# Mixture-of-experts results: stored in tile order and gathered by token, instead of scattered per tile

## What was changed

Each tile's result is stored whole to `y_rows` at rows t*128 to t*128+127 by SyncE, with a plain DMA. GpSimd issues all 39 gathers of token rows first. When all 39 stores have landed, it issues 32 more indirect gathers, one for each block of 128 tokens and each choice, that fetch from `y_rows` the rows at the tokens' places (`place_i`) into the buffers that the loads filled. VectorE waits for each block of tokens by itself. The signs, the spare rows and the index operations for the scatter are gone.

```diff
-Y_ROWS = PICKS * T + NT * P
+Y_ROWS = NT * P
 ...
         @block.sync
-            for i in range(DEEP):
-                sync.wait_ge(given[i], 16 * len(range(i, NT, DEEP)))
-            for i in range(CH):
-                for k in range(PICKS):
-                    src = y_rows[k * T + i * BANK:k * T + (i + 1) * BANK, :].rearrange("(s b) f -> b s f", b=P)
-                    dst = back[k][:].bitcast(F32).rearrange("p k (s f) -> p (k s) f", f=F)[:, 4 * i:4 * i + 4, :]
-                    sync.dma_start(dst, src).then_inc(back_in[i], 16)
+            for t in range(NT):
+                sync.wait_ge(y_ok, t + 1)
+                sync.dma_start(y_rows[t * P:(t + 1) * P, :], y[t % DEEP][:]).then_inc(given[t % DEEP], 16)
 ...
         @block.gpsimd
-            def scatter(t):
-                pool.wait_ge(y_ok, t + 1)
-                if t == 0:
-                    pool.wait_ge(give_ok, 1)
-                pool.indirect_dma_start(out=y_rows, in_=y[t % DEEP][:], in_offset=None,
-                                        out_offset=bass.IndirectOffsetOnAxis(ap=give_i[:, t:t + 1].bitcast(U32), axis=0))\
-                    .then_inc(given[t % DEEP], 16)
-
-            for t in range(AHEAD - 1):
+            for t in range(NT):
                 gather(t)
-            for t in range(NT):
-                if t + AHEAD - 1 < NT:
-                    gather(t + AHEAD - 1)
-                scatter(t)
+            for i in range(DEEP):
+                pool.wait_ge(given[i], 16 * len(range(i, NT, DEEP)))
+            for s in range(S):
+                for k in range(PICKS):
+                    j = k * S + s
+                    pool.indirect_dma_start(
+                        out=back_rows[k][:, s, :], out_offset=None, in_=y_rows,
+                        in_offset=bass.IndirectOffsetOnAxis(ap=place_i[:, j:j + 1].bitcast(U32), axis=0))\
+                        .then_inc(back_in[s], 16)
 ...
         @block.vector
-            chain(dve.tensor_copy(second[:], p_tab[:, 0:TABLE]))
-            chain(dve.scalar_tensor_tensor(size[:], second[:], -1.0, second[:], ALU.mult, ALU.max))
-            dve.tensor_scalar(take_i[:], size[:], -1.0, 0.0, ALU.add, ALU.max).then_inc(take_ok, 1)
-            chain(dve.tensor_scalar(second[:], p_tab[:, 0:TABLE], 0.0, float(T), ALU.is_lt, ALU.mult))
-            chain(dve.tensor_single_scalar(empty[:], size[:], 0.0, op=ALU.is_equal))
-            chain(dve.tensor_tensor(empty[:], empty[:], spare[:], ALU.mult))
-            chain(dve.scalar_tensor_tensor(second[:], size[:], -1.0, second[:], ALU.add, ALU.add))
-            dve.tensor_tensor(give_i[:], second[:], empty[:], ALU.add).then_inc(give_ok, 1)
+            dve.tensor_scalar(take_i[:], p_tab[:, 0:TABLE], -1.0, 0.0, ALU.add, ALU.max).then_inc(take_ok, 1)
 ...
-            for i in range(CH):
-                dve.wait_ge(back_in[i], 16 * PICKS)
+            for s in range(S):
+                dve.wait_ge(back_in[s], 16 * PICKS)
                 for k in range(PICKS):
-                    src = back[k][:].bitcast(F32).rearrange("p k (s f) -> p (k s) f", f=F)
-                    for s in range(4 * i, 4 * i + 4):
-                        if k:
-                            dve.wait_ge(back_added, 8 * i + s % 4 + 1)
-                        dve.scalar_tensor_tensor(h[:, s, :], src[:, s, :], weight[k][:, s:s + 1], h[:, s, :],
-                                                 ALU.mult, ALU.add).then_inc(back_added, 1)
-                for s in range(4 * i, 4 * i + 4):
-                    dve.wait_ge(back_added, 8 * i + 5 + s % 4)
-                    stats.rows(dve, s)
+                    wait(dve, back_added, PICKS * s + k)
+                    dve.scalar_tensor_tensor(h[:, s, :], back_rows[k][:, s, :], weight[k][:, s:s + 1], h[:, s, :],
+                                             ALU.mult, ALU.add).then_inc(back_added, 1)
+                dve.wait_ge(back_added, PICKS * s + PICKS)
+                stats.rows(dve, s)
```

More of the change, by code:

```diff
@@ L729, in build_ffn0 @@
         value = sp.sb("value", [P, PICKS, S])
-        start_t, spare = sp.sb("start_t", [P, TABLE]), sp.sb("spare", [P, TABLE])
+        start_t = sp.sb("start_t", [P, TABLE])
         run_on = sp.sb("run_on", [P, E0, J])
@@ L749, in build_ffn0 @@
         tile_v = sp.sb("tile_v", [P, J, TABLE], F32R)
-        size, second, empty = sp.sb("size", [P, TABLE]), sp.sb("second", [P, TABLE]), sp.sb("empty", [P, TABLE])
-        take_i, give_i = sp.sb("take_i", [P, TABLE], I32), sp.sb("give_i", [P, TABLE], I32)
+        take_i = sp.sb("take_i", [P, TABLE], I32)
         pick = sp.sb("pick", [P, S, E0])
@@ L778, in build_ffn0 @@
         p_t = [p_gate, p_tab]
-        back = [x_hi, x_lo]
+        back_rows = [x[:].bitcast(F32).rearrange("p k (s f) -> p (k s) f", f=F) for x in (x_hi, x_lo)]
         w_in = [sp.sem(f"w_in{i}") for i in range(2)]
@@ L788, in build_ffn0 @@
         lane_ok, tile_ok, table_made = sp.sem("lane_ok"), sp.sem("tile_ok"), sp.sem("table_made")
-        take_ok, give_ok, expert_ok = sp.sem("take_ok"), sp.sem("give_ok"), sp.sem("expert_ok")
+        take_ok, expert_ok = sp.sem("take_ok"), sp.sem("expert_ok")
         combine_ok = sp.sem("combine_ok")
@@ L803, in build_ffn0 @@
         given = [sp.sem(f"given{i}") for i in range(DEEP)]
-        back_in = [sp.sem(f"back_in{i}") for i in range(CH)]
+        back_in = [sp.sem(f"back_in{i}") for i in range(S)]
         back_added = sp.sem("back_added")
@@ L862, in _ @@
             for k in range(PICKS):
-                sign = 1 - 2 * k
-                pool.iota(value[:, k, :], pattern=[[sign * P, S]], base=sign, channel_multiplier=sign,
+                pool.iota(value[:, k, :], pattern=[[P, S]], base=1, channel_multiplier=1,
                           allow_small_or_imprecise_dtypes=True).then_inc(const_ok, 1)
@@ L867, in _ @@
                       allow_small_or_imprecise_dtypes=True).then_inc(const_ok, 1)
-            pool.iota(spare[:], pattern=[[P, TABLE]], base=PICKS * T + 1, channel_multiplier=1,
-                      allow_small_or_imprecise_dtypes=True).then_inc(const_ok, 1)
             pool.memset(run_on[:, :, 1:J], 1.0).then_inc(const_ok, 1)
             pool.memset(run_on[:, :, 0:1], 0.0).then_inc(const_ok, 1)
-            pool.wait_ge(const_ok, 8)
+            pool.wait_ge(const_ok, 7)
             pool.wait_ge(tri_ok, 2)
@@ L944, in count_places @@
                 pe.wait_ge(tri_ok, 3)
-                pe.wait_ge(const_ok, 8)
+                pe.wait_ge(const_ok, 7)
                 chosen = hot[:].rearrange("p e k s -> p (e k s)")
@@ L1025, in turn_hidden @@
                 if t == 0:
-                    pe.wait_ge(give_ok, 1)
+                    pe.wait_ge(take_ok, 1)
                 wait(pe, ht_lo_ok, t - 1)
@@ L1127, in _ @@
             dve.wait_ge(small_in, 64)
-            dve.wait_ge(const_ok, 8)
+            dve.wait_ge(const_ok, 7)
             made = p_gate[:, 0:S * 2 * E0].rearrange("p (s z e) -> p s z e", z=2, e=E0)
```

## What the kernel has to compute

```python
def _L0_ffn_ref(x, gate_w, gate_b, sw1, sb1, sw2, sb2, w1, b1, w2, b2):
    t = x.reshape(-1, 256)                       # 2048 tokens
    shared = gelu(t @ sw1 + sb1) @ sw2 + sb2
    probs = softmax(t @ gate_w + gate_b, axis=-1)
    topk_p, topk_i = top_k(probs, 2)             # of E = 8 experts
    combine = zeros((T, E)).at[arange(T)[:, None], topk_i].set(topk_p)
    h = gelu(einsum('td,edf->etf', t, w1) + b1[:, None, :])
    y = einsum('etf,efd->etd', h, w2) + b2[:, None, :]
    return einsum('te,etd->td', combine, y) + shared

h = tokens(x)
h = h + attention0(layernorm(h))
h = h + _L0_ffn_ref(layernorm(h), ...)           # the change acts here
h = h + attention1(layernorm(h), ...)
h = h + ffn1(layernorm(h), ...)
```

## The kernel as it stood

| what | value |
|---|---|
| time, median of 3 runs (lowest to highest) | 1523.12 us (1522.22 to 1527.53) |
| the profiled execution: its own time / its span | 1523.18 / 1521.3 us |
| GpSimd (POOL) busy, whole span | 519.7 us (34%) |
| TensorE (PE) busy, whole span | 1344.6 us (88%) |
| first gather of the stage issued | at 480.45 us |
| VectorE's index operations L1198 to L1205 | from 479.01 to 480.69 us |
| the 39 scatters (L895), first and last issued | at 507.5 and 604.7 us |
| 512 to 540 us: PE, DVE, ACT, POOL busy of 28.00 us | 22.83, 13.50, 14.19, 21.30 us |
| 615 to 625 us: PE, DVE, ACT, POOL busy of 10.00 us | 0.00, 10.00, 0.00, 0.00 us |

### One profiled run, no edit

The page is one execution under the profiler, slowest core; times in us unless marked ns, Lnnn a source line. Parts: engine busy times, 40 slices in busy tenths (PEclk is TensorE's granted clock), DMA queues, the critical chain, the costliest instruction groups (busy, mean ns, idle before and its releaser), DMA issues. The chain is left out here.

```text
span 1521.3 us, 26215 instructions
## 1 busy us (share of the span) xinstructions
PE 1344.6 (88%) x9088; PEld 1169.7 (77%) x9088; DVE 919.2 (60%) x1927; ACT 648.5 (43%) x1213; POOL 519.7 (34%) x444
## 2 busy tenths in 40 slices
PE   6899999999677886289999963999999999999996
PEld 4589999998675776077887842888888888888885
DVE  3647888788786443757777765444444544444542
ACT  2335444444242444113444541444545544444542
POOL 6300000000033576130000013555666665566653
PEclk9799999999867899589999985999999999999998
DMA  2200000000141232500000042444455554444432
GB/s 59 91 8 15 8 15 8 0 1 1 57 139 35 65 100 88 160 8 8 1 1 2 2 156 83 92 104 97 97 104 121 108 115 105 97 98 102 101 58 28
DMA packets 51734, 96.40 MB, mean 63 GB/s; under 512 B 9081, under 2 KB 36226, under 8 KB 49346
## 3 DMA queue, kind: packets, MB, share of 16 engines
q0 software_dynamic: 29600, 45.91, 15.5%
q1 hardware_dynamic: 22050, 49.38, 10.1%
HBM read 67.08 MB, written 28.18 MB: 63 GB/s over the span
## 5 line engine op out<-in xcount | busy, mean ns | idle before, releaser
L1936 POOL DMA_INDIRECT out<-f_y,f_slot_i x128 | 211.6, 1653 | 196.5 <-ACT f_y L2038 168.5
L1927 POOL DMA_INDIRECT f_rows<-xn_rows,f_slot_i x128 | 137.2, 1071 | 53.6 <-issue 35.0
L2077 DVE TENSOR_TENSOR f_hid<-f_p_value,f_silu 128x512 f32<-128x512 f32 x128 | 88.3, 690 | 105.4 <-PE f_p_value L71 105.4
L71 PE MATMUL f_p_y<-f_w_hi,f_hid_hi 128*128 128x256 f32 x512 | 149.4, 292 | 0.0
L2029 ACT CAST f_hid_hi<-f_hid 128x512 fp32r<-128x512 f32 x128 | 79.4, 621 | 154.1 <-DVE f_hid L2077 154.1
L71 PE MATMUL f_p_y<-f_w_lo,f_hid_hi 128*128 128x256 f32 x512 | 143.3, 280 | 0.0
L71 PE MATMUL f_p_y<-f_w_hi,f_hid_lo 128*128 128x256 f32 x512 | 143.2, 280 | 0.0
L2082 DVE TENSOR_TENSOR f_hid_lo<-f_hid,f_hid_hi 128x512 fp32r<-128x512 f32 x128 | 88.9, 694 | 69.3 <-ACT f_hid_hi L2029 66.5
L854 POOL MEMSET f_combine<- 128x16 f32 x1 | 0.1, 126 | 329.8 <-POOLq L119 329.8
L71 PEld LDWEIGHTS f_p_y<-f_w_hi,f_hid_hi 128*128 128x128 f32 x512 | 96.2, 188 | 4.3 <-ACT f_y L2038 1.4
L71 PEld LDWEIGHTS f_p_y<-f_w_hi,f_hid_lo 128*128 128x128 f32 x512 | 97.5, 190 | 0.0
(11 more groups left out here) (384 smaller groups left out, 4051.2 us busy)
## 6 DMA issues: line engine op xcount, KB each, us to landing
f_w<-in_f_w SPq DMA_DIRECT2D x16, 1024.0 KB, 5.4
f_w<-in_f_w SPq DMA_DIRECT2D x16, 512.0 KB, 5.4
f_w_raw<-in_f_w SPq DMA_DIRECT2D x9, 512.0 KB, 3.8
a_w_raw<-in_a_w SPq DMA_DIRECT2D x8, 256.0 KB, 2.5
xn_rows<-f0a_ln_xn SPq DMA_DIRECT2D x4, 512.0 KB, 5.7
f_x_hi<-y_rows SPq DMA_DIRECT2D x4, 512.0 KB, 7.3
f_x_lo<-y_rows SPq DMA_DIRECT2D x4, 512.0 KB, 7.9
out<-all_h SPq DMA_DIRECT2D x1, 2048.0 KB, 12.3
```

The costliest lines, as they stand in the source:

```text
L71: mm = pe.matmul(out, lhs, rhs, start=first and n == 0, stop=last and n == len(pairs) - 1)
L1927: pool.indirect_dma_start(out=rows[cc][:, q, :], out_offset=None, in_=rows_d, in_offset=slots(e, HALF * cc + q)).then_inc(rows_in[cc], 16)
L1936: pool.indirect_dma_start(out=out_rows, out_offset=slots(e, b), in_=y[cc][:, q, :], in_offset=None, compute_op=ALU.add).then_inc(added[b], 16)
L2077: dve.tensor_tensor(hid[f % 2][:], p_value[f % 2][:], silu[f % 2][:], ALU.mult)\
```

## Measured

Run time stayed within half a per cent, up by 0.32%.

The kernel takes 1529.25 us (median of 13 runs) against 1523.69 us before, measured beside it in as many runs: a ratio of 1.0032, with a 95% interval of 1.0023 to 1.0041. It is some 5.5 us slower: a small loss that stands clear of the spread. The profiled execution after the change has a span of 1527.5 us.

What follows compares the result with a forecast made beforehand. GpSimd's gather and scatter were taken to bound the loop; gains of 10.6 and 1.4 us there, against 32 serial gathers (41 us) behind it, moved the stretch's end from near 632.4 to about 638.5: +6 us, 1529 us, range 1521 to 1537.

Steps and rivals of the forecast that it cites:

- GpSimd bounds the loop, and falls off the path when the scatter goes: 39-tile loop: gather plus scatter take GpSimd about 2.56 of 2.67 us per tile; without the scatter some 1.28 us.
- The loop through ScalarE and VectorE is what remains, at 2.28 us per tile: 39-tile loop: ScalarE's 0.39 us idle per tile is the only slack, so the last result comes 10.6 us earlier.
- The loop might fall to TensorE's own busy time, about 2.1 us per tile, which would end at 1522 us: 39-tile loop, strongest way to the other side: 7 us more given back; no separate chance stated.
- 1.4 us gained from the shorter index chain ahead of the loop: Ahead of the loop: seven small VectorE operations become one, bringing the last result another 1.4 us earlier.
- The last store lands about 2.5 us later; 32 gathers at 1.28 us; landing 2.8 us; 1.2 us of VectorE: Behind the loop: store landed at 594.7, gathers take 41 us, last issued at 634.4, VectorE done about 638.5 us.
- The price is in making the gathers: Behind the loop: GpSimd issues 32 gathers in a row at 1.28 us, 41 us, in place of eight plain loads.
- The next stage moves whole behind VectorE's end: After the stretch behind the loop: the next attention starts behind it and moves whole, by the sum of +6 us.

## Looking back

### Why the prediction was right, and which of its terms were off

The forecast was 1529 us, slightly slower, and 1529.25 us was measured. **The main cause of the outcome is that the change takes one indirect DMA per tile out of a loop that GpSimd's indirect DMAs bounded and puts 32 others, one behind the other on GpSimd, into the stretch behind the loop, whose length they set.** The loop became 14.7 us shorter, the stretch 17.3 us longer and the step to the next stage 2.1 us longer. With the loop's half of the change alone (plain loads in token order behind it) the kernel took 1507.07 us, 0.9887 of before; with the gathers' half alone 1550.57 us, 1.016 of before. So the gain is there, and the gathers take it back and a little more.

Point by point:

- *GpSimd bounds the loop, and falls off the path when the scatter goes.* Right. GpSimd was busy or issuing for 81.5 of the 88 us from 512 to 600 us before, and TensorE waited 17.8 us for gathered rows there. After the change nothing waits for a gather in the loop.
- *The loop through ScalarE and VectorE is what remains, at 2.28 us per tile.* The mechanism was right: with a third of the loop's expert matmuls left out TensorE's busy share fell from 95% to 80% and the pace only from 2.155 to 2.087 us, while ScalarE and VectorE waited for hardly anything but each other. The size was off: the loop came out 14.7 us shorter, not 10.6. The slack that had been read, ScalarE's 12.9 us of idle time before its first cut, 0.39 us per tile, was nearly right: up to the 36th result a tile took 2.65 us before and 2.23 us after, 0.42 us less. What was mis-sized is the subtraction. The forecast took 0.39 from a tile of 2.67 us, read in the running loop, and set the 2.28 us that it got against a mean of 2.56 us, which holds the quicker run-out too. That left 0.28 us per tile; 38 times 0.39 us would have been 14.8 us.
- *The loop might fall to TensorE's own busy time, about 2.1 us per tile, which would end at 1522 us.* It did not. The mean pace of 2.155 us is near that figure, but the run with fewer matmuls shows that TensorE's work is worth only 0.07 us per tile of it.
- *1.4 us gained from the shorter index chain ahead of the loop.* Not in the two traces compared: the bias matmuls ahead of the loop began 2.0 us earlier after the change, but the first result was copied 0.7 us later (507.6 against 506.9 us), because these matmuls ran at another clock. Between kernels in which they ran at the same clock the shorter chain does pay, 1.6 to 3.2 us, as shown below.
- *The last store lands about 2.5 us later; 32 gathers at 1.28 us; landing 2.8 us; 1.2 us of VectorE.* Right to within half a us each: 2.5 us from the end of the last copy to the first gather, 1.25 us each, 2.7 us to land, 1.7 us from VectorE's first add of the last block to the end of its last statistics. The stretch from the last result to VectorE's end grew from 28.8 to 46.1 us.
- *The price is in making the gathers.* Tested: with half the bytes per row GpSimd was busy 945 ns per gather as with whole rows, the DMA engines were busy 20% of a stretch of gathers in place of 37%, and the time stayed at 1.0031 of before.
- *The next stage moves whole behind VectorE's end.* Not quite: the step to the next stage took 3.67 us in place of 1.57. The prediction had no term for it; the last section shows what the step follows.

That the forecast hit the time so closely is luck, because its errors cancel: the loop gained 4.1 us more than forecast and the stretch behind it lost 0.9 us less, while 2.1 us were lost at the loop's start, 2.1 us in the step to the next stage and 0.8 us in later stages. The direction and the two large terms, a gain in the loop and a larger loss behind it, were forecast rightly.

The Trainium skill, in "DMA: Bandwidth & Descriptors", section "Anatomy of one DMA — SWDGE (gpsimd) path", calls the time of descriptor generation small and says that many descriptors can be issued before their cost shows. This trace does not agree for gathers in a row: 0.95 us of GpSimd for 128 rows, 1.25 us from one to the next, which paces the whole stretch. In "Perfetto Trace Analysis", section "DMA Instruction — SWDGE (GPSIMD)", it says that the profiler's end of such an instruction is the end of descriptor generation and not of the transfer. The run with half rows agrees: the record stayed at 945 ns, while the landing went from 2.7 to 2.5 us.

### What to carry to other kernels

Before moving work out of a loop, multiply its price by its number in the place where it lands: an indirect DMA that costs 1.25 us was a 0.4 us matter beside other work (39 scatters, 14.7 us) and a full 1.25 us where 32 of them followed one another. Then take off what it hides: these 32 took 40 us and made the stretch only 17 to 19 us longer, because VectorE's 20 us of adding ran beside them. A lookup by index that can only start when all results are in memory stands on the path; a scatter inside the loop pays for the order while the tiles are still being made. To see how much a loop will give, look for the loop that takes over and read its slack, as here ScalarE's 0.39 us per tile. Then set a pace of the running loop against a pace of the running loop, and not against a mean over its run-out.

### What the runs showed that had not been expected

**The next stage waits for GpSimd, long after GpSimd's last record.** In the three kernels that end the stage with the 32 gathers and have no scatters (the change, half rows, fewer matmuls), 7.08 us pass on GpSimd between its last gather and the next stage, the same in all three, while the time from VectorE's last operation to the next stage is 3.67, 3.87 and 3.64 us. So the step follows GpSimd and not VectorE. With the scatters kept, GpSimd's time is 10.27 us. The next stage thus begins 3.6 to 3.9 us behind VectorE's last operation, and 6.89 us with the scatters kept, against 1.57 us before, when the last scatter lay 28 us back, and 1.20 us with plain loads. The wait is longer in the kernel with more indirect DMAs in the stage (110 against 71); two points don't say whether their number is the cause, and it was not tried. What GpSimd does in that time no trace shows.

**The clock ahead of the loop hid a shorter chain.** TensorE's matmuls for the experts' second bias, ahead of the loop, began 2 us earlier after the change (485.30 against 487.27 us) and ended later. The stretch at the beginning of them, before the change and after it (the stretch, its us, busy us of PE, PEld, DVE, ACT and POOL, the granted clock, the DMA share, GB/s):

```profile
485.00:490.00 5.00, 4.92 (x22) 3.00 (x21) 1.27 (x2) 2.12 (x4) 2.12 (x3) 0.75 0.33 88
490.00:495.00 5.00, 5.00 (x16) 3.72 (x15) 2.16 (x4) 0.00 (x0) 0.00 (x0) 0.60 0.00 0
```
```profile
485.00:490.00 5.00, 5.00 (x13) 3.76 (x12) 1.38 (x2) 0.70 (x2) 1.48 (x2) 0.50 0.34 78
490.00:495.00 5.00, 5.00 (x13) 3.86 (x13) 2.06 (x3) 0.00 (x0) 0.00 (x0) 0.50 0.00 0
```

Before, part of them ran at 2.4 GHz (granted 0.75 and 0.60); after, all at 1.2 GHz (0.50), with TensorE busy throughout. The six kernels' traces part into two sorts by these matmuls. In the four where all of them ran at 1.2 GHz (granted 0.50 from 485 to 500 us) they took 13.3 to 13.4 us from the first start to the last, and the first result was copied at 509.8 us with the long chain (scatters kept, gathers behind) and at 507.6, 506.6 and 507.6 us with the short one (the change, half rows, fewer matmuls). In the two where part of them ran at 2.4 GHz they took 10.7 and 10.8 us, and it was copied at 506.9 us with the long chain (before) and at 505.3 us with the short one (plain loads; granted 0.84 from 485 to 490 us). So at the same clock ahead of the loop the short chain is worth 1.6 to 3.2 us, and the clock 1.3 to 2.9 us. Each profile is one execution, and both clocks appear with either chain; why an execution gets the one or the other stays open.
